# The delta-rule stage of an eight-stage transformer kernel: projections, outputs, weight loads and the loop's turn of TensorE reordered

### What does this kernel compute?

```python
    def _L3_attn_ref(hidden_states, w_qkvz, w_ba, conv_w, A_log, dt_bias, norm_weight, w_out):
        ...
        q, k, v, z = jnp.split(qkvz, [DK, 2 * DK, 2 * DK + DV], axis=-1)
        ...
        mixed = lax.conv_general_dilated(mixed, conv_w, (1,), [(K_CONV - 1, 0)], ..., feature_group_count=CONV_DIM)
        ...
        g = -jnp.exp(A_log) * jax.nn.softplus(a + dt_bias)
        beta = jax.nn.sigmoid(b)
        q = _l2norm(q) * DK ** (-0.5)
        k = _l2norm(k)
        ...
        def step(Sstate, xs):
            q_t, k_t, v_t, g_t, b_t = xs
            Sstate = Sstate * jnp.exp(g_t)[..., None, None]
            kv = jnp.einsum('bhk,bhkv->bhv', k_t, Sstate)
            delta = (v_t - kv) * b_t[..., None]
            Sstate = Sstate + k_t[..., :, None] * delta[..., None, :]
            o_t = jnp.einsum('bhk,bhkv->bhv', q_t, Sstate)
            return (Sstate, o_t)
        ...
        o = o * lax.rsqrt(var + EPS) * norm_weight * jax.nn.sigmoid(z)
        return o.reshape(Bsz, Sl, VDIM) @ w_out.T
```

### What does the change do?

- Query, key and value weights come in three transfers, each with a semaphore of its own, loaded as soon as their kind has been projected; the layout in memory puts the kinds outside.
- Beside the chunks, TensorE has the key and query projections at 0, 1, 4 and 5, two output pairs at 6 and 7, value projections at 8 and 9, the z projections and the other output pairs at 10 to 13 between the inverse products, which move one chunk later. `decay_upto` stands ahead of the first chunk. PSUM banks are dealt anew.
- GpSimd multiplies the outputs by the gate (instead of the norms) right behind their squares, and builds the two-sided blocks of the inverse (`sided`), until now VectorE's.
- VectorE and ScalarE follow in order; TensorE's loop turns at chunk 10 instead of between two steps.

```diff
-        w, wz, wo = ph.sb("w", [P, KC, 3, P]), ph.sb("wz", [P, KC, P]), ph.sb("wo", [P, H])
+        w, wz, wo = ph.sb("w", [P, 3, KC, P]), ph.sb("wz", [P, KC, P]), ph.sb("wo", [P, H])
...
-        PROJ = (A3, A3 + 1, A3, A3 + 1, B3, B3 + 1)
-        GATE = (A3, B3)
-        YB, ZB, ZTB = A3 + 1, A3, B3 + 1
-        POUT = (B3, A3, B3 + 1, B3)
+        PROJ = (B3, B3 + 1, A3, A3 + 1, A3, A3 + 1)
+        GATE = (B3, B3)
+        YB, ZB, ZTB, BELOWB, ABOVEB = B3 + 1, A3 + 1, A3, A3 + 1, D3 + 1
+        MEAN = (A3, A3 + 1)
+        POUT = (B3, B3 + 1, A3, B3 + 1)
...
@@ -2256,32 +2257,46 @@
 
         @block.sync
         def _(sp):
-            def load_w(pr):
-                sp.dma_start(w[:], dram["d3_w"][at(pr), :, :, 0:3, :].rearrange("o p k c n -> (o p) k c n")).then_inc(wload, 16)
+            def load_w(pr, kind):
+                sp.dma_start(w[:, kind], dram["d3_w"][at(pr), :, kind].rearrange("o p k n -> (o p) k n")).then_inc((wkload, wqload, wvload)[kind], 16)
 
             def load_wz(pr):
-                sp.dma_start(wz[:], dram["d3_w"][at(pr), :, :, 3, :].rearrange("o p k n -> (o p) k n")).then_inc(wzload, 16)
+                sp.dma_start(wz[:], dram["d3_w"][at(pr), :, 3].rearrange("o p k n -> (o p) k n")).then_inc(wzload, 16)
 
             def load_wo(pr):
                 sp.dma_start(wo[:], dram["d3_wo"][at(pr)].rearrange("o p n -> (o p) n")).then_inc(woload, 16)
+
+            def after_kinds(p):
+
+                n, pr, b = p
+                for kind in range(3):
+                    sp.wait_ge(proj, 6 * n + 2 * kind + 2)
+                    load_w(pr + 1, kind)
 
             def start(f, p):
                 sp.dma_start(cw[:], dram["d3_cw"]).then_inc(load, 16)
                 sp.dma_start(nw[:], dram["d3_nw"]).then_inc(load, 16)
-                load_w(0)
+                for kind in range(3):
+                    load_w(0, kind)
                 load_wz(0)
+                after_kinds(p)
 
             def step(t, u, f, p):
                 n, pr, b = u
-                if b == 0 and p:
-                    sp.wait_ge(proj, 12 * (pr + 1))
-                    load_w(pr + 1)
+                if b == 0 and t:
+                    if p:
+                        sp.wait_ge(proj, 6 * p[0] + 2)
+                    else:
+                        sp.wait_ge(pz, 4 * pr)
+                    load_wz(pr)
                 if b == 1:
-                    sp.wait_ge(y_p, 8 * pr) if not isinstance(pr, int) or pr > 0 else None
+                    if p:
+                        sp.wait_ge(proj, 6 * p[0] + 1)
+                    else:
+                        sp.wait_ge(y_p, 8 * pr)
                     load_wo(pr)
-                    if f:
-                        sp.wait_ge(pz, 4 * (pr + 1))
-                        load_wz(pr + 1)
+                    if p and not (isinstance(pr, int) and pr == PAIRS3 - 2):
+                        after_kinds(p)
 
             run(sp, start, step, lambda t: None)
...
@@ -2326,11 +2341,21 @@
                     pool.tensor_tensor(sqo[:, half(g)], sqo[:, half(g)], qsq[:, b, half(g)], ALU.add).then_inc(sqa, 1)
 
             def gated(t):
+
                 n, pr, b = t
                 for g in range(2):
-                    pool.wait_ge(rs_d, 2 * n + g + 1)
+                    pool.wait_ge(o_d, 2 * n + 2)
                     pool.wait_ge(zv, 2 * n + g + 1)
-                    pool.tensor_tensor(flat(rs[:, grp(g), :]), flat(rs[:, grp(g), :]), zs[:, b, half(g)], ALU.mult).then_inc(rz, 1)
+                    pool.tensor_tensor(o[:, half(g)], o[:, half(g)], zs[:, b, half(g)], ALU.mult).then_inc(rz, 1)
+
+            def sided(f):
+
+                shaped = lambda v: v.rearrange("p (i x c) -> p i x c", x=2, c=DB3)
+                both = lambda v: v.unsqueeze(2).broadcast_to([P, DB3, 2, DB3])
+                sides = ct[:, SIDE3].unsqueeze(1).unsqueeze(3).broadcast_to([P, DB3, 2, DB3])
+                pool.wait_ge(sub, SUBS * (f[0] + 1))
+                pool.tensor_tensor(shaped(xm), both(grid(xb).rearrange("p i c -> p c i")), sides, ALU.mult).then_inc(xm_d, 1)
+                pool.tensor_tensor(shaped(xmT), both(grid(xb)), sides, ALU.mult).then_inc(xm_d, 1)
 
             def start(f, p):
                 pool.tensor_copy(identb[:], core.ident[:]).then_inc(const, 1)
@@ -2341,16 +2366,17 @@
                     pool.tensor_tensor(gm[:, grp(g), :], mask(LE), per_chunk(scal(gl, f[1], f[2])[:, grp(g)]), ALU.mult).then_inc(gm_d, 1)
                 scaled(f)
                 solve(f)
+                sided(f)
                 gates(p)
 
             def step(t, u, f, p):
                 if t:
                     squares(t)
+                    gated(t)
                 if f:
                     scaled(f)
                     solve(f)
-                if t:
-                    gated(t)
+                    sided(f)
                 if p:
                     gates(p)
 
...
-                hold(xd_d, 2 * f[0] + 2)
+                hold(xd_d, 2 * f[0] + 1)
...
                 hold(y_d, f[0] + 1)
+                hold(xd_d, 2 * f[0] + 2)
...
+            def key_side(t, u, f):
...
+                if t:
+                    hold(xa, 4 * n)
+                    hold(zv, 2 * n)
+                if f:
+                    turn_keys(f)
+                    hold(x_d, 2 * n + 2)
+                    hold(y4_d, 2 * n + 2)
+                    decay(f)
                 hold(xtx, 6 * n + 6)
-                if f:
-                    decay(f)
                 hold(v_ev, n + 1)
...
-                def single(c):
-
-                    if c == 0 and f:
-                        pe.wait_ge(at_d, 2 * f[0] + 1)
-                        decay_upto(f)
-                    if c == 1 and t:
-                        if f:
-                            pe.wait_ge(at_d, 2 * f[0] + 2)
-                        mean_square(t)
-                    if c == 4 and f:
-                        hold(at_d, 2 * f[0] + 2)
-                        if t:
-                            hold(lnd, 2 * n)
-                        turn_values(f)
-                    m = {2: 0, 3: 1, 5: 2, 6: 3, 7: 4, 8: 5}.get(c)
-                    if p and m is not None:
-                        if m == 0:
-                            pe.wait_ge(egx, 2 * f[0] + 2)
-                        if m in (2, 3):
-                            pe.wait_ge(ev, 6 * p[0] + m - 1)
-                        if m == 4:
-                            pe.wait_ge(v_ev, f[0] + 1)
-                        project(p, m)
-                    if c == 9:
-                        if p:
-                            pe.wait_ge(ev, 6 * p[0] + 3)
-                        elif f:
-                            pe.wait_ge(egx, 2 * f[0] + 2)
-                        project_z(u, 0)
-                    if c == 10:
-                        if p:
-                            pe.wait_ge(ev, 6 * p[0] + 5)
-                        elif f:
-                            pe.wait_ge(v_ev, f[0] + 1)
-                        else:
-                            pe.wait_ge(lnd, 2 * n)
-                        project_z(u, 1)
-                        if f:
-                            if p:
-                                hold(ev, 6 * p[0] + 4)
-                            inverse_y(f)
-                    if c == 11:
-                        if t:
-                            pe.wait_ge(zv, 2 * n + 2)
-                            project_out(t, 0)
-                        if f:
-                            hold(zv, 2 * n + 1)
-                            inverse_z(f)
-                            if p:
-                                hold(ev, 6 * p[0] + 6)
-                            inverse_zt(f)
-                    if c == 12:
-                        if t:
-                            if f:
-                                pe.wait_ge(x_d, 2 * f[0] + 1)
-                            project_out(t, 1)
-                        if f:
-                            inverse_below(f)
-                    if c == 13:
-                        if t:
-                            if f:
-                                pe.wait_ge(x_d, 2 * f[0] + 2)
-                            project_out(t, 2)
-                        if f:
-                            inverse_above(f)
-                    if c == 14 and t:
-                        pe.wait_ge(xa, 4 * n + 1)
-                        project_out(t, 3)
-
+                if f:
+                    pe.wait_ge(at_d, 2 * f[0] + 1)
+                    decay_upto(f)
                 hold(mt_d, 2 * n + 2)
                 hold(pt_d, 2 * n + 2)
+
+            def states(t, u, f, p, first, last):
+                n, pr, b = u
+
+                def beside(c):
+
+                    if p and c in (0, 1):
+                        if c == 0:
+                            pe.wait_ge(at_d, 2 * f[0] + 2)
+                        project(p, c)
+                    if c == 2 and t:
+                        pe.wait_ge(egx, 2 * n + 4 if f else 2 * n + 2)
```

(192 more changed lines are left out.)

5 lines of the change are left out of this document (removed).

### What did one profiled run look like?

How to read it: one execution, slowest core, us unless ns; L and a number is a source line. 1 busy time by engine, 2 the same in 40 slices (tenths; PEclk the granted TensorE clock), 3 DMA queues, 4 the chain that set the end, 5 groups by cost and what they waited for, 6 DMA issues and landing times. The chain is left out here.

```text
span 5226.2 us, 114358 instructions
## 1 busy us (share of the span) xinstructions
PE 4337.6 (83%) x47632; PEld 2647.8 (51%) x47632; DVE 2346.7 (45%) x3890; ACT 1807.6 (35%) x2794; POOL 1123.9 (22%) x1569
## 2 busy tenths in 40 slices
PE   6799869999956858788998688888888888888879
PEld 3233734554434534456567355555555555555547
DVE  5923253343451343422321465555555555556431
ACT  2065122122120113231110455555555555555431
POOL 2000110000032322200000243333333334334300
PEclk9599589999977958888996788888888888889888
DMA  1000000000022410001000000000000000000000
GB/s 42 1 1 1 26 32 9 0 9 3 0 97 81 137 38 0 1 21 49 0 1 5 10 7 8 8 8 8 8 8 8 9 8 8 8 8 8 4 13 17
DMA packets 37375, 92.21 MB, mean 18 GB/s; under 512 B 6402, under 2 KB 26661, under 8 KB 33408
## 3 DMA queue, kind: packets, MB, share of 16 engines
q1 hardware_dynamic: 26560, 69.45, 4.0%
q0 software_dynamic: 6144, 11.62, 0.7%
q10 hardware_dynamic: 4224, 4.19, 0.3%
HBM read 69.96 MB, written 20.45 MB: 17 GB/s over the span
## 5 line engine op out<-in xcount | busy, mean ns | idle before, releaser
L2391 PE MATMUL ps<-h_normT,h_w 128*128 128x512 f32 x768 | 381.5, 621 | 10.3 <-DMA h_w<-in_d_w 7.8
L2871 DVE SCALAR_TENSOR_TENSOR h_cv<-h_raw,h_cw,h_cv 128x1023 f32<-128x1023 f32 (+2 forms) x288 | 369.9, 1285 | 24.5 <-ACT h_cv L2707 21.4
L3000 DVE SCALAR_TENSOR_TENSOR h_st<-h_st,d_gcs,ps 128x64 f32<-128x64 f32 x448 | 122.4, 273 | 469.2 <-PE ps L2663 469.2
L2318 POOL TENSOR_TENSOR h_gm<-h_gm,h_tmp 128x15 f32<-128x15 f32 (+7 forms) x480 | 255.7, 533 | 37.6
L877 PE MATMUL ps<-a_probT,a_v 128*128 128x512 f32 x512 | 231.2, 611 | 25.3 <-DVE a_probT L939 25.3
L854 PE MATMUL ps<-a_qkT 128*128 128x512 f32 x512 | 230.0, 593 | 3.1 <-DVE a_v L930 3.1
L2326 POOL TENSOR_TENSOR h_sq<-h_sq,h_qsq 128x512 f32<-128x512 f32 x64 | 79.6, 1264 | 710.5 <-ACT h_sq L2850 710.5
L2460 PE MATMUL ps<-h_wo,h_o 128*128 128x256 f32 x512 | 221.0, 576 | 6.2 <-DVE h_o L2945 5.9
L2317 POOL TENSOR_TENSOR h_tmp<-h_gm 128x15 f32<-128x15 f32 (+7 forms) x480 | 206.2, 430 | 92.4 <-DVE h_gm L2916 57.3
L2663 PEld LDWEIGHTS ps<-h_st,h_mT 64*64 64x64 f32 x1792 | 97.3, 143 | 234.4 <-issue 226.5
L2775 ACT ACTIVATE h_y<-ps 32x512 f32<-32x512 f32 x64 | 37.6, 588 | 509.9 <-PE ps L2382 509.1
(11 more groups left out here) (515 smaller groups left out, 9586.4 us busy)
## 6 DMA issues: line engine op xcount, KB each, us to landing
m_wgu<-in_m_wgu SPq DMA_DIRECT2D x8, 1408.0 KB
h_w<-in_d_w SPq DMA_DIRECT2D x16, 384.0 KB
m_wd<-in_m_wd SPq DMA_DIRECT2D x8, 704.0 KB
m_rows_in<-r_zero SPq DMA_DIRECT2D x4, 1024.0 KB
e_xe<-m_rows_in SPq DMA_DIRECT2D x8, 512.0 KB
m_rows_out<-e_y ACTq DMA_DIRECT2D x8, 512.0 KB
e_wgu<-in_e_wgu SPq DMA_DIRECT2D x1, 3520.0 KB
a_t_raw<-in_t_w SPq DMA_DIRECT2D x4, 768.0 KB, 4.4
```

The source lines that it names most:

```text
L2318: c.link(pool.tensor_tensor(target, target, part, ALU.subtract))
L2391: last = pe.matmul(ps[:, PROJ[m], :], w[:, k, kind, :], hT[:, k, b * S + tb * BANK:b * S + (tb + 1) * BANK], start=(k == 0), stop=(k == KC ...
L2871: dve.scalar_tensor_tensor(out=d, in0=raw[:, kind, 0:S - back], scalar=tap(pr, kind, TAPS3 - 1 - back), in1=d, op0=ALU.mult, op1=ALU.add). ...
```

### How long did it take before?

| | |
|---|---|
| median of three runs | 5195.92 us (5193.46 to 5197.98) |
| profiled execution | 5228.0 us, its span 5226.2 us |
| PE busy in the span | 4337.6 us, 83% |
| PEld | 2647.8 us, 51% |
| DVE | 2346.7 us, 45% |
| ACT | 1807.6 us, 35% |
| POOL | 1123.9 us, 22% |
| projection, L2391, 128x512 out, x768 | 381.5 us, 621 ns each |
| output product, L2460, 128x256 out, x512 | 221.0 us, 576 ns each |

### Faster or slower?

The edit saved 1.8% of the run time.

| | before | changed |
|---|---|---|
| median | 5194.69 us | 5100.23 us |
| ratio, 95% interval | | 0.9822 [0.9805, 0.9839] |
| span of the profiled execution | 5226.2 us | 5095.0 us |
| from the first decay product of the stage to the last | 1973.5 us | 1891.0 us |

The medians differ by 94 us, 1.8%. The two profiled executions differ by more, 131 us: 35 us of it lie ahead of the first decay product, almost all in code that both kernels share (the profiled execution of the kernel before, 5228.0 us, is 33 us longer than its median), 82 us lie between the first and the last decay product, and 13 us behind them.

A forecast was written before the change was run, and what follows sets the result against it. TensorE was taken to set the pace of the delta-rule stage's 30 steps, losing time to idling and a low clock. 5,196 - 100 (idle) - 100 (clock) + 50 (key side) + 40 (turned values) = 5,086, say 5,085 us; range 4,940 to 5,210.

The forecast's parts named there:

- Faster: Whole kernel: the outcome that the change lowers the time, forecast at 5,085 us; chance 0.79.
- the same: Whole kernel: the outcome that the change leaves the time as it was; chance 0.05.
- The clock: TensorE in the delta-rule stage: with fewer gaps its clock holds better, saving 100 us.
- the 300 us of clock lost: Delta-rule stage: mean clock 0.84, the missing 0.16 over some 1,880 us is about 300 us; a third counted.
- The idle time: TensorE's waits at inverse products, scattered blocks and pT: filling them gives half of 197.6 us, 100 us.
- The turned values: Values turn one chunk earlier, behind the last convolution, so TensorE waits: 1.3 us a step, 40 us added.
- The key side: Output copies and inverse pieces precede key squares, gate products precede scaled decays: 50 us added; low clock may begin there.
- the turn of the loop: First key transposes, every second step: 54.2 us of stalls there taken as moved, not saved, so zero.
- way to slower: Clock falls on the key side, large projections behind it run at half speed: 5,256 us; slower has chance 0.16.
- three weight transfers: Start of the stage: loading query, key and value weights in three transfers saves a few us.

The follow-up runs named there:

- second pair: The kernel before and the changed kernel, each with 128 empty TensorE instructions ahead of the stage: 5203.61 us and 5088.69 us.

### Why was the prediction right, and which of its steps missed?

The forecast was 5,085 us with a range of 4,940 to 5,210; the kernel takes 5100.23 us, 94 us less than the 5194.69 us of before, ratio 0.9822 [0.9805, 0.9839]. "Faster" had a chance of 0.79. The gain is clear of the noise but under 2%; with a bar of 2% it would be "the same", which had 0.05. The way and most of the mechanism were right; that the total came so near was in part luck, since steps that missed made up for each other.

**The main cause.** The stage got faster for the most part because TensorE's clock was low for less of it. Its granted clock went from 0.84 to 0.90, and 34,868 matmuls took 60.8 us less busy time of the 82.4 us that the stage lost (89.7 of 111.2 us in a second pair of profiles). The new order of work does this: with the order alone, the loop turning between steps as before, the kernel took 5070.49 us, a ratio of 0.9744, more than the whole gain, and its busy time fell by 108.5 us and its idle time by 3.8 us. Part of it are the output products, half of them moved to chunks 6 and 7 at the full clock: 585 to 456 ns each, 52.8 us in all, against 33.9 us that the z projections lost, now at chunks 10 and 12. The Trainium skill, TensorE: Matmul & The Clock Gate, Part 1, names two levels, 1.2 GHz for an idle array and 2.4 GHz for a busy one; the trace agrees on the levels, with four output matmuls at 2.08 us where the granted clock is 0.50 and 1.13 us where it is 1.00. Which piece of the order did most (outputs early, or projections between the inverse products) was not taken apart. The change's other part, the loop's turn at chunk 10, gave as much as the whole change when it was put into the kernel before by itself (0.9802), and took something away when added to the new order.

**The clock.** The prediction counted a third of the 300 us of clock lost in the stage, 100 us. The busy time fell by 60.8 us, or 89.7 us in the second pair: the right mechanism, sized too large. Counted as the prediction did, missing clock times length, 316 us were lost before (0.16 of 1973.5) and 189 us after (0.10 of 1891.0), so 127 us came back. Such a count is more than time, since a part of the low stretches is idle: of 23.8 us at a clock of 0.50 TensorE was busy for 17.8. The prediction also said that the low clock might begin on the key side, behind its waits. It hardly does: as before, its stretches begin at the inverse products, now also behind the turn, and nearly all end by the first decay product, only that they last 3 to 10 us instead of mostly 17 to 27.

**The idle time.** It was to give 100 us at the filled gaps. Two of these did close: 60.0 us of waits for the scattered blocks and 49.8 us for pT are gone, 110 us. But the inverse products' stalls without a releaser, which the prediction lumped in with them, grew from 96.3 to 124.4 us over the stage. In the kernel before they come 127 matmuls with as many weight loads apart, 254 instructions. The supply of instructions is a likely cause, which no run shows by itself. Moving the two-sided blocks to GpSimd had no part in the closed gaps: with them back on VectorE the kernel took 5092.11 us, ratio 0.9798, and no wait came back.

**The turned values.** They were to cost 40 us, 1.3 us a step, as TensorE waits for the last convolution. The trace has that wait with 50.5 us in 31 places: right in place, and a little too small. With the convolution put one chunk earlier it was 27.3 us and the kernel took 5055.64 us, ratio 0.9712. The stage was 41.8 us shorter for 23.2 us less of this wait, so that a wait here costs more than its own length.

**The key side.** It was charged 50 us for ScalarE's copies and for GpSimd's gate products, which now stand ahead of the scaled decays. TensorE's wait at the second key products rose from 6.2 to 56.5 us. The size was right and the path wrong. VectorE never waited for the decays. GpSimd's products ran beside its three 16-wide instructions, which took 455, 752 and 1,046 ns instead of 232, 175 and 175 ns, 1.7 us a step. With only the gate products moved behind the decays two of them fell to 175 ns, the wait to 12.0 us, and the kernel took 5025.72 us, ratio 0.9660 [0.9629, 0.9690]: their place cost 1.6% of the time, some 75 to 85 us, more than was charged. ScalarE's copies can have had at most the remaining 12 us of the wait.

**The step that failed: the turn of the loop.** Its 54.2 us of stalls at the first key transposes were taken as moved, not saved, and the turn so set to zero. It is neither. In the kernel before, the turn at chunk 10 alone gave 5100.11 us, ratio 0.9802. It took 61.9 us off the idle time and 34.8 us off the busy time, and brought the second step of each pair from about 67 to 60 us; the turn's two stalls of about 2 us each had fallen into the stretch at the low clock. In the new order it lost: 0.9822 with it, 0.9744 without, 0.9795 and 0.9755 when both were padded with empty instructions, so 0.4 to 0.8%. There the turn stalls the first z projection: 1.79 us idle, and then 3.51 us for four matmuls instead of 1.96 us, at a granted clock of 0.54. The prediction had named large projections at half speed as its way to slower, but on the key side and not behind the turn. With the turn between steps the wait at the second key products was 36.1 us instead of 56.5, so the stall there was in part time that the key side used. That the two gains don't add is measured. Why they fail to by as much as 2.7 points is only partly explained. The position of the code ahead of the loop isn't it, since 128 empty instructions there moved no stall and changed the time by 0.3% at most; the position inside the loop stays open.

**The sum.** -100 for idle time, +40 and +50 for new waits make -10 us of idle time; it was -21.6 us, with the turn in it. With -100 for the clock against -60.8 us, the forecast of -110 us stands against -82 us in the stage and -94 us in all. The order by itself would have been about -133 us (0.0256 of 5,208 us), and the turn's place gave part of that back. The few us for the three weight transfers are about 1 us at the stage's start, where TensorE's wait for the weights went from 7.8 to 6.6 us.

### What carries over to other kernels?

Ask of each large piece not only which gap it fills but at which clock it runs there: the same output products took 585 ns on average while all stood among the stalls, and 456 ns when half of them were moved ahead. Work moved from VectorE to GpSimd, or earlier on GpSimd, has to be laid against what VectorE does at that moment; here a 16-wide instruction took six times as long beside a product of GpSimd's (1,046 ns instead of 175). Test two edits that aim at the same loss one by one: here each of them gave at least as much as the two together (0.9744 and 0.9802 against 0.9822).

### What did the runs show of the hardware?

- VectorE's small float32 instructions on SBUF beside a GpSimd product of 128x512: 175 ns became 752 and 1,046 ns with two SBUF inputs, 232 ns became 455 ns with one, while the reciprocal (253 ns) and the reduction (1,220 ns) didn't change. The Trainium skill, GPSIMD Engine Reference, section Specifications, has the SBUF interfaces shared with VectorE, with contention for instructions in a 2-port mode or with two SBUF inputs; this trace agrees, with the 1,046 ns of the two-input product that is back at 176 ns once the gate products are elsewhere.
- The low clock goes on through busy time: in the kernel before it stood at 0.50 over 5 us with TensorE busy for all 5.00 of them, in one of the stretches of mostly 17 to 27 us at this level that followed the stalls of the inverse products.
- The loop's turn cost TensorE 82.9 us of stalls at the head of the steps in one order of the work and 24.4 us of idle time in the middle of them in another, and the first kernel was the faster one, by 0.8%. In the first the wait at the second key products was 20.4 us shorter, and the busy time 47.7 us.
